# Recurrent stage of a two-layer mixer: PE's queue reordered, the query written to PSUM, the residual added by TensorE

## The chip, the cores and the metric

One Trainium2 chip, one core. The metric is the device time of one execution in microseconds. In this text PE is the matmul engine (TensorE), DVE is VectorE, ACT is ScalarE, POOL is GpSimd, SP is SyncE. PSUM is the accumulator memory of eight banks that PE writes and DVE and ACT read and write here; POOL works on SBUF.

## The reference

The whole program embeds 16 images of 64 patches, appends 128 text tokens to each (192 tokens of width 64), and runs attention, a mixture of eight experts, a recurrent fast-weight layer, and a last expert layer over half of the tokens, each with a residual. The change touches the recurrent layer alone, which runs over the 16 images as time, with the 192 tokens as batch and 8 heads of width 32:

```
o = layer_norm(x, ln_g, ln_b)
q, k, v, rk, rv, beta, rbeta = split(einsum('sbd,ed->sbe', o, slow_W))
q, k = sum_norm(elu(q)+1), sum_norm(elu(k)+1);  rk = softmax(rk)
def ff_step(W, (qt, kt, vt, bt)):
    W = W + (bt * (vt - W kt)) outer kt
    return W, W qt
def rec_step((R, h), (zt, kt, vt, bt)):
    q_rec = softmax(h)
    R = R + (bt * (vt - R kt)) outer kt
    h = zt + R q_rec
    return (R, h), h
out = x + einsum('sbe,de->sbd', hs, out_W)
```

## The kernel before

The matrices W and R are never stored. With u_j the update of step j and k_j its key, W k_t is the sum over j < t of (k_j . k_t) u_j, and W q_t the sum over j <= t of (k_j . q_t) u_j. The kernel keeps all keys (`KK`) and all updates (`UU`) of both memories; a row is 24 units (2 memories of 12) of 32 numbers in each of 128 partitions. Iteration t of the stage (t = 0 to 15, one per image) does four things:

- Update: the gram numbers k_j . k_t times -beta weigh the old updates (`weigh_values`, L1409, on DVE, two rows per chunk, or L459 on POOL for the oldest rows, `old_products`). PE adds them and the values up with the identity as weights (`sum_update`), into banks 5 and 6. ACT copies the sum to `UU` (L708, semaphore `u_evac`).
- Query: of the first memory it comes from the projection (`QE1`, POOL). Of the second it is the softmax of the state of t-1: DVE takes the maximum in PSUM (L1431) and subtracts it (L1432), ACT takes the exponential in place in `QE2` (L701), DVE adds up both queries (L1466) and copies `QE2` into PSUM as `query2` (L1469).
- Coefficients k_j . q_t: POOL multiplies for the first memory (L450), DVE for the second (L1419), DVE adds up both (L1422, L1425).
- Reading: the coefficients weigh the updates (L1409 again; the oldest rows on POOL, L469, `old_reading`), PE adds them up in bank 4 (`sum_reading`). This is the state h of step t. The reading product that contains the newest row waits for `u_evac`; POOL's L469 waits for `u_sum`, PE's signal that the update sum is complete.

Beside this, PE turns the state of t-1 (L738), ACT copies the turned state (L683, L685), PE multiplies with the output weights (`output_rows`), and DVE adds the result to the residual `h` (`add_out`, L1442). PE also projects image t+2 into banks 0 and 1 in two parts (`project`), between which ACT must empty the banks (`pre`, L661 to L673).

Each engine has its own instruction queue, written out by hand, and runs it strictly in order; semaphores tie the queues together. All matmuls carry line L734 and all transposes L738, since helpers issue them. A matmul of 384 float32 columns shows as two records in the trace. DVE's products for PE go through a ring of three buffers (`SUM_ROWS`).

How much there is to do grows with t: update chunks on DVE number 1, 1, 1, 1, 2, 2, 3, 3, 4, 4, 5, 5, 6, 6, 7 for t = 1 to 15, and reading chunks 1, 2, 1, 2, 2, 3, 3, 3, 3, 4, 4, 5, 5, 6, 6.

Of the kernel before, what the change touches and what calls it, by code (L numbers as in the profile page):

```python
# [6 lines left out]
ALU = mybir.AluOpType  # L7
# [5 lines left out]
D = 64  # L13
SEQ = GRID * GRID + 128
P = 128
# [13 lines left out]
def token_mixer_kernel(nc, x, txt, tok_W, tok_b, Wq, Wk, Wv, Wo, Wg, bg, W1, b1, W2, b2, slow_W, out_W,  # L29
                       ln_g, ln_b, wr, br, w1, fb1, w2, fb2, out):  # L30
    ctx = ExitStack()
    with ctx:
# [244 lines left out]
        state = ps[:, HS_BANK, 0:HALF_ROW].rearrange("p (u d) -> p u d", d=DH)  # L277

# [236 lines left out]
        def _(act):  # L515
# [171 lines left out]

            def state_out(t):
# [25 lines left out]
            transposed_state(IMAGES - 1)  # L714

# [16 lines left out]
        def _(pe):  # L732
# [268 lines left out]
            def project(t):  # L1001
# [3 lines left out]
                here, there = xT[:, SEQ * t:SEQ * t + P], xT[:, SEQ * t + P:SEQ * t + SEQ]  # L1005
                for b in range(2):
                    last = mm(ps[:, b, 0:3 * FEATURES], here, slowT[:, 3 * b:3 * b + 3, :])
                last.then_inc(proj_ready, 1)
                pe.wait_ge(raw_ready, 10 * t + 5)
                mm(ps[:, 0, 0:2 * FEATURES], here, slowT[:, 6:8, :])  # L1010
# [6 lines left out]
            def sum_update(t):  # L1017

                wait(pe, u_evac, t - 1)
                for c in range(update_chunks(t)):  # L1020
                    m = sums_before(t, False) + c
                    pe.wait_ge(prod_ready, m + 1)
                    for i in range(min(2, t - 2 * (c + old_chunks(t)))):
                        for half in range(2):
                            last = mm(ps[:, U_BANK + half, 0:HALF_ROW], ident[:, :],
                                      SUM_ROWS[m % 3][:, i, HALF_ROW * half:HALF_ROW * half + HALF_ROW],
                                      start=(c == 0 and i == 0), stop=False)
                    last.then_inc(summed, 1)
# [36 lines left out]
            def output_rows(t):  # L1065
# [5 lines left out]
                last.then_inc(hsT_ready, 1)  # L1071
                pe.wait_ge(hsT_evac, 2 * t + 2)
# [10 lines left out]
            project(0)  # L1083
            project(1)
            for t in range(IMAGES):
# [481 lines left out]
```

## Time and profile before

| | |
|---|---|
| median of 3 runs | 1038.29 us (1037.36 to 1039.47) |
| the profiled execution | 1039.49 us, span 1037.7 us |
| busy over the span | PE 80%, DVE 77%, POOL 49%, ACT 27% |
| the recurrent stage | 356 to 965 us of the span |
| mean granted clock of PE, whole span | 0.849 |

Busy shares are of the whole span; since each engine waits for others, the order of the queues matters as much as the work. "PEclk" in a row of stretches is the granted clock of PE as a share of full speed: 1.00 is 2.4 GHz, 0.50 is 1.2 GHz, and a number between is a mean of the two over the stretch. In a row in order of time, the bracket behind it tells how long its engine had been idle before, and on whom it waited.

### The profile page before, as it was taken

The page shows a single profiled execution, that of the slowest core. Times are in us where ns is not written, and L with a number is a line of the kernel's source. Part 1 is how long each engine was busy: PE and PEld are TensorE (multiplying, and loading weights), DVE is VectorE, ACT ScalarE, POOL GpSimd, SP SyncE. Part 2 cuts the span into 40 slices and gives each one's busy share as a digit, 9 for nine tenths or more (in the row PEclk, how much of TensorE's full clock was granted, in tenths as well). Part 3 has the DMA queues.
Part 4 walks back from the last instruction along what each step waited for, and adds up shares of the span by engine and source line. Part 5 has one row for each costly group of instructions (what it writes and reads, how often), then busy time and mean ns, then how long its engine had stood idle before and what let it go on. Part 6 is the DMA issues. An engine that isn't in the chain of part 4 may idle for free. (4 is left out here: it accounts for less than half of the span.)

```text
span 1037.7 us, 10759 instructions
## 1 busy us (share of the span) xinstructions
PE 833.9 (80%) x3674; PEld 514.8 (50%) x3674; DVE 798.8 (77%) x1077; ACT 282.2 (27%) x862; POOL 503.7 (49%) x201
## 2 busy tenths in 40 slices
PE   6989999857994368788998899897888797779483
PEld 6967777654442224444444454453445353335362
DVE  2457777564436647878999999999999999895787
ACT  0147666534442234322222201202020200000231
POOL 2000000010000055899999999998989797832101
PEclk9979999968998557878888898897979798989765
DMA  9300000000000000000000000000000000000001
GB/s 167 55 1 1 1 1 1 1 1 1 0 0 1 0 0 1 1 1 0 1 1 0 1 0 1 0 1 0 1 0 1 0 1 0 1 0 1 0 0 31
DMA packets 17619, 7.10 MB, mean 7 GB/s; under 512 B 10012, under 2 KB 17382, under 8 KB 17574
## 3 DMA queue, kind: packets, MB, share of 16 engines
q1 hardware_dynamic: 10950, 3.95, 2.3%
q10 hardware_dynamic: 6400, 2.41, 1.6%
q8 instruction: 28, 0.46, 0.2%
q0 software_dynamic: 224, 0.14, 0.2%
q14 instruction: 17, 0.14, 0.0%
HBM read 5.71 MB, written 0.79 MB: 6 GB/s over the span
## 5 line engine op out<-in xcount | busy, mean ns | idle before, releaser
L734 PE MATMUL ps<-prod,ident 128*128 128x384 f32 x752 | 293.1, 549 | 34.8 <-DVE prod L1409 34.6
L734 PEld LDWEIGHTS ps<-prod,ident 128*128 128x128 f32 x752 | 158.3, 215 | 177.7 <-issue 53.7
L442 POOL TENSOR_TENSOR prod<-keys 128x2304 f32<-128x2304 f32 (+2 forms) x45 | 203.3, 4530 | 2.0 <-DVE ps L1388 0.9
L1409 DVE TENSOR_TENSOR prod<-values,ps 128x1536 f32<-128x1536 f32 (+1 forms) x102 | 164.0, 1618 | 3.7 <-PE ps L734 3.1
L734 PE MATMUL ps<-slowT,xT 64*128 64x486 f32 (+3 forms) x224 | 96.1, 743 | 41.8 <-ACT beta L670 41.0
L450 POOL TENSOR_TENSOR prod<-keys,QE 128x1536 f32<-128x1536 f32 (+3 forms) x40 | 117.8, 2957 | 10.2 <-DVE ps L1422 10.1
L1388 DVE TENSOR_REDUCE ps<-prod 128x72 f32<-128x2304 f32 (+2 forms) x45 | 102.9, 2290 | 7.6 <-POOL prod L442 7.4
L412 POOL MEMSET expert_mask<- 128x3072 f32 x1 | 2.7, 2658 | 203.5 <-DVE h L1269 203.5
L433 POOL TENSOR_TENSOR keys<-exp_qk,relu_qk 128x384 f32<-128x384 f32 x16 | 16.0, 999 | 169.7 <-ACT beta L670 169.7
L734 PE MATMUL ps<-xn,ident 128*128 128x384 f32 x272 | 93.1, 490 | 0.7 <-POOL xn L459 0.7
L576 ACT ACTIVATE probs<-ps,negmax 128x192 f32<-128x192 f32 x192 | 78.2, 421 | 46.5 <-DVE negmax L1240 46.1
L1240 DVE TENSOR_REDUCE negmax<-ps 128x4 f32<-128x768 f32 x48 | 45.9, 957 | 38.3 <-PE ps L734 38.3
L734 PEld LDWEIGHTS ps<-slowT,xT 64*64 64x64 f32 (+1 forms) x224 | 32.1, 224 | 84.8 <-ACT beta L670 59.6
L469 POOL TENSOR_TENSOR xn<-values,coef_old 128x3072 f32<-128x3072 f32 (+1 forms) x13 | 56.9, 4374 | 33.5 <-DVE coef_old L1484 22.3
L734 PEld LDWEIGHTS ps<-xn,ident 128*128 128x128 f32 x272 | 52.4, 193 | 38.9 <-issue 2.6
L1419 DVE TENSOR_TENSOR prod<-keys,ps 128x1536 f32<-128x1536 f32 (+3 forms) x40 | 60.4, 1510 | 2.6
L1422 DVE TENSOR_REDUCE ps<-prod 128x48 f32<-128x1536 f32 (+3 forms) x40 | 60.5, 1514 | 0.0
L1425 DVE TENSOR_REDUCE ps<-prod 128x48 f32<-128x1536 f32 (+3 forms) x40 | 60.4, 1511 | 0.0
L708 ACT ACTIVATE values<-ps 128x768 f32<-128x768 f32 x15 | 12.2, 811 | 176.9 <-PE ps L734 176.9
L701 ACT ACTIVATE QE<-QE 128x384 f32<-128x384 f32 x15 | 7.8, 523 | 184.6 <-DVE QE L1432 184.6
L1326 DVE TENSOR_TENSOR hid<-hid,ps 128x512 f32<-128x512 f32 x48 | 30.8, 683 | 27.9 <-ACT hid L633 24.3
L734 PE MATMUL ps<-x_both,Qs 64*128 64x192 f32 x384 | 49.1, 372 | 2.0 <-ACT x_both L541 1.7
(205 smaller groups left out, 1333.0 us busy)
## 6 DMA issues: line engine op xcount, KB each, us to landing
pixels<-in_x_dram ACTq DMA_DIRECT2D x24, 64.0 KB, 8.0
pixels<-in_x_dram SPq DMA_DIRECT2D x24, 64.0 KB, 7.5
out_dram<-h SPq DMA_DIRECT2D x3, 256.0 KB, 2.6
W_raw<-in_L_ffn_W_dram SPq DMA_DIRECT2D x2, 256.0 KB, 10.6
h<-in_txt_dram ACTq DMA_DIRECT2D x2, 128.0 KB, 6.9
h<-in_txt_dram ACTq DMA_DIRECT2D x1, 256.0 KB, 9.5
W_sb<-in_L_ffn_W_dram SPq DMA_DIRECT2D x1, 256.0 KB, 11.7
tokW_raw<-in_L_tok_W_dram SPq DMA_DIRECT2D x1, 192.0 KB, 3.6
```

The lines of the kernel that those rows point to most:

```text
L442: pool.tensor_tensor(GRAM_ROWS[m % 2][:, 0:n, :], KK[:, 3 * c:3 * c + n, :], by_unit(KK[:, t, :], n), ALU.mult).then_inc(gram_prod, 1)
L450: pool.tensor_tensor(COEF1_ROWS[m % 2][:, 0:n, :], KK[:, 4 * c:4 * c + n, 0:HALF_ROW], by_unit(QE1[t % 2][:, :, :].rearrange("p u d -> p ( ...
L469: pool.tensor_tensor(FOUR_ROWS[:, 4 - n:4, :].rearrange("p t (r d) -> p t r d", d=DH), UU[:, 0:n, :].rearrange("p t (r d) -> p t r d", d=D ...
L576: act.activation(probs[e][:, k, :], ps[:, bank, col:col + SEQ], ACT.Exp, bias=negmax[e][:, k:k + 1], accum_out=rowsum[e][:, k:k + 1]).then ...
L734: return pe.matmul(o, lhsT, rhs, start=start, stop=stop)
L1240: dve.tensor_reduce(negmax[e][:, 4 * r:4 * r + 4].rearrange("p (g i) -> p g i", g=2), ps[:, bank:bank + 2, 0:2 * SEQ].rearrange("p g (i s) ...
L1326: dve.tensor_tensor(hid[e % 4], hid[e % 4], ps[:, 2 + e % 2, :], ALU.mult).then_inc(masked, 1)
L1388: dve.tensor_reduce(gram[:, 3 * c:3 * c + n, :], by_width(GRAM_ROWS[m % 2][:, 0:n, :]), axis=AXL.X, op=ALU.add)\
L1409: dve.tensor_tensor(by_width(SUM_ROWS[m % 3][:, 0:n, :]), by_width(UU[:, first:first + n, :]), over_width(weights[:, first:first + n, :]), ...
L1419: st.count(dve.tensor_tensor(to, k4, query2.unsqueeze(1).to_broadcast([P, n, 3, 4 * DH]), ALU.mult))
L1422: dve.tensor_reduce(c4[:, :, 0:UNITS], by_width(COEF1_ROWS[m % 2][:, 0:n, :]), axis=AXL.X, op=ALU.add)\
L1425: st.count(dve.tensor_reduce(c4[:, :, UNITS:BOTH], by_width(COEF2_ROWS[:, 0:n, :]), axis=AXL.X, op=ALU.add))
```

## The change

On PE, `sum_update` is cut into `sum_chunk` and `sum_end`, `project` into two functions, `output_rows` into the turning (`turn_state`) and the rest. The turning and the first part of the projection now stand behind the third update chunk, the output rows and the rest of the projection behind the fourth, and the end of the update sum (old rows, values) behind all of it. `output_rows` adds the residual `h` as a product with the identity, so that PSUM holds the finished rows. ACT copies these back to `h` (`rows_out`) in place of DVE's addition. In ACT's queue the copy of u now stands behind the copies of the turned state and behind all of `pre`. ACT writes the exponential of the state straight to `query2` in PSUM, and DVE's copy is gone; DVE reduces the second query there, later than before.

```diff
             for t in range(IMAGES):
                 if t:
                     act.wait_ge(soft_in, t)
-                    act.activation(QE2[:, :, :], QE2[:, :, :], ACT.Exp).then_inc(soft_exp, 1)
+                    act.activation(query2, QE2[:, :, :].rearrange("p (g u) d -> p g (u d)", g=3), ACT.Exp).then_inc(soft_exp, 1)
                     state_out(t - 1)
                 if t + 1 < IMAGES:
                     rk_softmax(t + 1)
                 if t:
-
+                    transposed_state(t - 1)
+                if t + 2 < IMAGES:
+                    pre(t + 2)
+                if t:
                     act.wait_ge(u_sum, t)
                     act.activation(UU[:, t, :].rearrange("p (b r) -> p b r", b=2), ps[:, U_BANK:U_BANK + 2, 0:HALF_ROW],
                                   ACT.Copy).then_inc(u_evac, 1)
-                    transposed_state(t - 1)
-                if t + 2 < IMAGES:
-                    pre(t + 2)
+                if t:
+                    rows_out(t - 1)
...
+            def rows_out(t):
+                act.wait_ge(mixo_ready, t + 1)
+                for s, tile, c in token_rows(t):
+                    act.activation(h[s, tile, :], ps[s, OUT_BANK, 3 * P + c:3 * P + c + D], ACT.Copy).then_inc(mixo_used, 1)
...
-                for o_, c0, c1 in parts:
+                for (o_, c0, c1), (s, tile, _) in zip(parts, token_rows(t)):
+                    mm(o_, ident[s, s], h[s, tile, :], stop=False)
                     for c in range(2):
-                        last = mm(o_, hsT[:, c, c0:c1], WoutT[:, c, :], start=(c == 0), stop=(c == 1))
+                        last = mm(o_, hsT[:, c, c0:c1], WoutT[:, c, :], start=False, stop=(c == 1))
                 last.then_inc(mixo_ready, 1)
...
             for t in range(IMAGES):
+                ahead = t + 2 < IMAGES
+                for c in range(3):
+                    sum_chunk(t, c)
                 if t:
-                    sum_update(t)
+                    turn_state(t - 1)
+                if ahead:
+                    project(t + 2)
+                sum_chunk(t, 3)
+                if t:
                     output_rows(t - 1)
-                if t + 2 < IMAGES:
-                    project(t + 2)
+                if ahead:
+                    project_rest(t + 2)
+                for c in range(4, update_chunks(t)):
+                    sum_chunk(t, c)
+                if t:
+                    sum_end(t)
                 sum_reading(t)
...
                 update_chunk(t, 1)
                 if more:
                     keys_in(t + 1)
+                dve.wait_ge(query_ready, t + 1)
                 if t:
                     soft(t - 1)
+                else:
+                    st.count(dve.memset(query2, 1.0))
+                st.count(dve.tensor_reduce(qsum[:, 0:UNITS], QE1[t % 2][:, :, :], axis=AXL.X, op=ALU.add))
+                if t:
+                    dve.wait_ge(soft_exp, t)
                 update_chunk(t, 2)
-                dve.wait_ge(query_ready, t + 1)
-                for memory, query_ in enumerate((QE1[t % 2], QE2)):
-                    if t and memory == 1:
-                        dve.wait_ge(soft_exp, t)
-                    st.count(dve.tensor_reduce(qsum[:, UNITS * memory:UNITS * memory + UNITS], query_[:, :, :], axis=AXL.X, op=ALU.add))
-                if t:
-                    dve.wait_ge(hs_ready, t)
-                st.count(dve.tensor_copy(query2, QE2[:, :, :].rearrange("p (g u) d -> p g (u d)", g=3)))
                 sums = st.n
                 if more:
                     keys(t + 1)
+                if t:
+                    dve.wait_ge(hs_ready, t)
                 dve.wait_ge(vec, sums)
                 dve.sem_inc(queries_summed, 1)
+                st.then(dve.tensor_reduce(qsum[:, UNITS:BOTH].rearrange("p (g u) -> p g u", g=3),
+                                          query2.rearrange("p g (u d) -> p g u d", d=DH), axis=AXL.X, op=ALU.add))
                 st.count(dve.reciprocal(qsum[:, :], qsum[:, :]))
...
-                if t:
-                    add_out(t - 1)
-            add_out(IMAGES - 1)
```

PE's queue in t=3, before; `xn` holds the old rows, `values` is the newest row, `hs` the state, `slowT` and `WoutT` the projection's and the output's weights:

```order
L734 MATMUL ps<-xn,ident 128x384 [waits old_prod]
L734 MATMUL ps<-xn,ident 128x384 x3
L734 MATMUL ps<-values,ident 128x384 [waits values_ready]
L734 MATMUL ps<-values,ident 128x384
L738 MATMUL ps<-ident,hs 128x128 [waits mixo_used,hs_ready]
L738 MATMUL ps<-ident,hs 128x128 x2
L734 MATMUL ps<-WoutT,hsT 128x64 [waits hsT_evac]
L734 MATMUL ps<-WoutT,hsT 128x64
L734 MATMUL ps<-WoutT,hsT 64x64 x2
L734 MATMUL ps<-slowT,xT 128x486 [waits raw_ready]
L734 MATMUL ps<-slowT,xT 128x486
L734 MATMUL ps<-slowT,xT 128x324 [waits raw_ready]
```

The end of the same part of PE's queue after the change, from the last output products on:

```order
L750 MATMUL ps<-WoutT,hsT 128x64 x2
L750 MATMUL ps<-h,ident 64x64
L750 MATMUL ps<-WoutT,hsT 64x64 x2
L750 MATMUL ps<-slowT,xT 128x324 [waits raw_ready]
L750 MATMUL ps<-slowT,xT 64x162
L750 MATMUL ps<-slowT,xT 64x486
L750 MATMUL ps<-slowT,xT 64x162
L750 MATMUL ps<-slowT,xT 64x486
L750 MATMUL ps<-xn,ident 128x384 [waits old_prod]
L750 MATMUL ps<-xn,ident 128x384 x3
L750 MATMUL ps<-values,ident 128x384 [waits values_ready]
L750 MATMUL ps<-values,ident 128x384
```

The old rows and the values, which stood ahead of the turning, now stand behind the whole projection.

DVE's queue in t=11 from the maximum of the state to the fourth update chunk, before:

```order
L1431 TENSOR_REDUCE top<-ps 128x12 [waits old_summed,summed]
L1432 TENSOR_TENSOR QE<-ps,top 128x384 [waits vec]
L1409 TENSOR_TENSOR prod<-values,ps 128x1536 [waits summed]
L1466 TENSOR_REDUCE qsum<-QE_1 128x12 [waits query_ready]
L1466 TENSOR_REDUCE qsum<-QE 128x12 [waits soft_exp]
L1469 COPY ps<-QE 128x3x128 [waits hs_ready]
L1378 TENSOR_REDUCE ksum<-keys 128x24 [waits query_ready,key_ready,rk_exp,keys_ready,vec]
L1379 RECIPROCAL ksum<-ksum 128x24 [waits vec]
L1475 RECIPROCAL qsum<-qsum 128x24 [waits vec]
L1409 TENSOR_TENSOR prod<-values,ps 128x1536 [waits summed]
```

The same place after the change:

```order
L1472 TENSOR_REDUCE top<-ps 128x12 [waits old_summed,summed,query_ready]
L1473 TENSOR_TENSOR QE<-ps,top 128x384 [waits vec]
L1494 TENSOR_REDUCE qsum<-QE_1 128x12
L1450 TENSOR_TENSOR prod<-values,ps 128x1536 [waits summed,soft_exp]
L1419 TENSOR_REDUCE ksum<-keys 128x24 [waits query_ready,key_ready,rk_exp,keys_ready,vec]
L1420 RECIPROCAL ksum<-ksum 128x24 [waits vec]
L1505 TENSOR_REDUCE qsum<-ps 128x12 [waits hs_ready,vec]
L1507 RECIPROCAL qsum<-qsum 128x24 [waits vec]
L1450 TENSOR_TENSOR prod<-values,ps 128x1536 [waits summed]
```

The copy is gone, the third update chunk now waits for the exponential, and the second query is reduced behind the key sums.

## Rows read from the trace of the kernel before

**Rows 1.** Busy time of each engine in the recurrent stage
```profile
core 0: us, PE busy (x) PEld busy (x) DVE busy (x) ACT busy (x) POOL busy (x), PEclk, DMA share, GB/s
356.00:965.00 609.00, 515.58 (x1484) 273.59 (x1484) 533.50 (x531) 112.75 (x304) 489.08 (x175) 0.85 0.00 0
```

**Rows 2.** Waits, 380 to 966 us: us in total, times, longest
```profile
POOL xn L469 <- DVE coef_old L1484: 22.3, 6, 6.7
...
DVE top L1431 <- PE ps L734: 20.0, 10, 5.3
...
DVE ps L1388 <- POOL prod L442: 7.4, 13, 1.2
```

**Rows 3.** In order of time, t=3: start, us, engine, line, [idle before <-releaser]
```profile
431.73 2.85 PE L734 MATMUL ps<-xn,ident 128*128 128x384 f32 x8 [0.29 <-POOL xn L459]
431.80 0.47 ACT L693 ACTIVATE hs<-ps 128x384 f32<-128x384 f32 x1
...
435.70 0.49 PE L738 MATMUL ps<-ident,hs 128*128 128x128 f32 x3
...
437.21 1.03 PE L734 MATMUL ps<-WoutT,hsT 128*128 128x64 f32 x8 [1.02 <-ACT hsT L685]
...
438.17 1.90 PE L734 MATMUL ps<-slowT,xT 64*128 64x486 f32 x4
...
440.03 1.75 DVE L1409 TENSOR_TENSOR prod<-values,ps 128x1536 f32<-128x1536 f32 x1
...
442.27 3.81 PE L734 MATMUL ps<-slowT,xT 64*128 64x324 f32 x10 [2.20 <-ACT beta L670]
...
454.15 0.56 DVE L1431 TENSOR_REDUCE top<-ps 128x12 f32<-128x384 f32 x1 [5.32 <-PE ps L734]
```

**Rows 4.** Busy time and granted clock, second half of t=3's projection
```profile
440.07:446.01 5.94, 3.74 (x11) 1.28 (x11) 5.87 (x8) 2.08 (x6) 5.94 (x3) 0.58 0.00 0
```

**Rows 5.** In order of time, t=1
```profile
393.51 0.47 ACT L693 ACTIVATE hs<-ps 128x384 f32<-128x384 f32 x1
...
395.24 0.81 ACT L708 ACTIVATE values<-ps 128x768 f32<-128x768 f32 x1 [0.85 <-PE ps L734]
...
399.22 1.75 DVE L1409 TENSOR_TENSOR prod<-values,ps 128x1536 f32<-128x1536 f32 x1
...
405.35 5.31 PE L734 MATMUL ps<-prod,ident 128*128 128x384 f32 x8
```

**Rows 6.** The maxima that end t=2, t=4 and t=5
```profile
430.19 0.56 DVE L1431 TENSOR_REDUCE top<-ps 128x12 f32<-128x384 f32 x1 [2.40 <-PE ps L734]
...
480.21 0.56 DVE L1431 TENSOR_REDUCE top<-ps 128x12 f32<-128x384 f32 x1 [1.71 <-PE ps L734]
...
508.32 0.56 DVE L1431 TENSOR_REDUCE top<-ps 128x12 f32<-128x384 f32 x1 [1.69 <-PE ps L734]
```

**Rows 7.** POOL's product of the old rows, t=8
```profile
589.96 5.38 POOL L469 TENSOR_TENSOR xn<-values,coef_old 128x3072 f32<-128x3072 f32 x1
```

**Rows 8.** PE's reading and the maximum that ends t=11
```profile
721.50 11.99 PE L734 MATMUL ps<-prod,ident 128*128 128x384 f32 x32
...
738.76 0.56 DVE L1431 TENSOR_REDUCE top<-ps 128x12 f32<-128x384 f32 x1 [1.08 <-PE ps L734]
```

**Rows 9.** In order of time, t=11, from the subtraction to the fourth chunk
```profile
690.99 0.56 DVE L1432 TENSOR_TENSOR QE<-ps,top 128x384 f32<-128x384 f32 x1
...
691.58 0.52 ACT L701 ACTIVATE QE<-QE 128x384 f32<-128x384 f32 x1 [17.41 <-DVE QE L1432]
...
694.05 0.55 DVE L1469 COPY ps<-QE 128x384 f32<-128x384 f32 x1
...
696.00 1.70 DVE L1409 TENSOR_TENSOR prod<-values,ps 128x1536 f32<-128x1536 f32 x1
```

**Rows 10.** DVE's addition of output rows, all of the stage
```profile
L1442 DVE TENSOR_TENSOR h<-h,ps 128x64 f32<-128x64 f32 (+1 forms) x32 | 6.3, 218 | 14.4 <-PE ps L734 13.6
```

**Rows 11.** In order of time, the readings of t=15
```profile
938.86 3.42 DVE L1409 TENSOR_TENSOR prod<-values,ps 128x1536 f32<-128x1536 f32 x2
...
940.96 15.75 PE L734 MATMUL ps<-prod,ident 128*128 128x384 f32 x48
```

More of the change, by code:

```diff
@@ L277, in token_mixer_kernel, with token_rows @@
         state = ps[:, HS_BANK, 0:HALF_ROW].rearrange("p (u d) -> p u d", d=DH)
+        def token_rows(t):
+            q = t // 2
+            if t % 2 == 0:
+                return (slice(0, P), 3 * q, 0), (slice(0, D), 3 * q + 1, D)
+            return (slice(D, P), 3 * q + 1, 0), (slice(0, P), 3 * q + 2, D)
         def bs(a, i):
@@ L1004, in project @@
                 wait(pe, raw_ready, 10 * t)
-                here, there = xT[:, SEQ * t:SEQ * t + P], xT[:, SEQ * t + P:SEQ * t + SEQ]
+                here = xT[:, SEQ * t:SEQ * t + P]
                 for b in range(2):
@@ L1008, in project, with project_rest @@
                 last.then_inc(proj_ready, 1)
+            def project_rest(t):
                 pe.wait_ge(raw_ready, 10 * t + 5)
+                here, there = xT[:, SEQ * t:SEQ * t + P], xT[:, SEQ * t + P:SEQ * t + SEQ]
                 mm(ps[:, 0, 0:2 * FEATURES], here, slowT[:, 6:8, :])
@@ L1015, in project, with sum_chunk, sum_end @@
                 last.then_inc(proj_ready, 1)
[L1017 to L1028, printed above, removed]
+            def sum_chunk(t, c):
+                if c >= update_chunks(t):
+                    return
+                if c == 0:
+                    wait(pe, u_evac, t - 1)
+                m = sums_before(t, False) + c
+                pe.wait_ge(prod_ready, m + 1)
+                for i in range(min(2, t - 2 * (c + old_chunks(t)))):
+                    for half in range(2):
+                        last = mm(ps[:, U_BANK + half, 0:HALF_ROW], ident[:, :],
+                                  SUM_ROWS[m % 3][:, i, HALF_ROW * half:HALF_ROW * half + HALF_ROW],
+                                  start=(c == 0 and i == 0), stop=False)
+                last.then_inc(summed, 1)
+            def sum_end(t):
                 if old_chunks(t):
@@ L1077, in output_rows @@
                     parts = ((o[D:P, 0:D], 0, D), (o[:, D:2 * D], D, SEQ))
[L1078 removed]
+                for (o_, c0, c1), (s, tile, _) in zip(parts, token_rows(t)):
+                    mm(o_, ident[s, s], h[s, tile, :], stop=False)
                     for c in range(2):
[L1080 removed]
+                        last = mm(o_, hsT[:, c, c0:c1], WoutT[:, c, :], start=False, stop=(c == 1))
                 last.then_inc(mixo_ready, 1)
[L1083 to L1084 removed]
+            for t in range(2):
+                project(t)
+                project_rest(t)
             for t in range(IMAGES):
+                ahead = t + 2 < IMAGES
+                for c in range(3):
+                    sum_chunk(t, c)
                 if t:
[L1087 to L1090 removed]
+                    turn_state(t - 1)
[3 more added lines that the diff above has]
+                if t:
+                    output_rows(t - 1)
+                if ahead:
[4 more added lines that the diff above has]
+                    sum_end(t)
                 sum_reading(t)
+            turn_state(IMAGES - 1)
             output_rows(IMAGES - 1)
@@ L1349, in _ @@
             dve.wait_ge(tr_evac_v, 6 + 3)
-            st.then(dve.memset(QE2[:, :, :], 1.0))
             def over_time(a, n):
```

14 lines of the change are left out of this document (3 added, 11 removed).

## The prediction

> **What bounds the kernel now.** I read the page's busy shares first, then the busy time of the recurrent stage alone, then its waits, then single iterations in order of time. The stage runs from 356 to 965 us of a span of 1037.7 us. In it PE is busy 515.6 us, DVE 533.5 us and POOL 489.1 us out of 609, at a mean granted clock of 0.85 [rows 1]: three engines are each within a fifth of full, so no single engine sets the time. What the waits show is who is late at which point [rows 2]. DVE waits 20.0 us in 10 iterations at the row maximum of the state (L1431) for PE to finish the reading sums, and 7.4 us for POOL's gram products. POOL waits 22.3 us in 6 iterations for DVE's `coef_old`. I call an iteration by its t and end it at the L1431 of the next one.
>
> The edit does two different things. It takes work off DVE (a copy and an addition), and it changes where in PE's queue the turning, the projection and the output rows stand. The second is the larger.
>
> **PE's queue.** In t=3 [rows 3] PE closes the update sum with the old rows and the values (431.73 to 435.70, 4.0), turns the state at 435.70, waits 1.02 us for ScalarE to copy it, writes the output rows, projects image 5 (438.17), waits 2.20 us for ScalarE to empty the banks, and does the rest of the projection in 3.81 us. Only at 446.01, where the stretch of [rows 4] ends, does it take the reading product whose making began at 440.03. DVE then has nothing to do until 454.15, after 5.32 us of idling. The two waits, 3.2 us, stand in each iteration up to t=13, and the stretch in which PE was held like this had a granted clock of 0.58, that is mostly the lower level, 1.2 GHz [rows 4].
>
> After the change PE turns the state as soon as it is copied out (431.80 + 0.47 = 432.3), then projects: 0.49 + 1.90, to 434.7. ScalarE copies the turned state meanwhile, so the output rows follow at once: 1.03 for 8 records, and the two added identity products are 4 records more, 0.5, to 436.2. ScalarE frees the projection banks 2.2 after 434.7, at 436.9. The rest takes 3.81 as in the row, or about half of it at full clock: 438.8 to 440.7. Then the old rows and the values, 4.0: 442.8 to 444.7. PE is then free 1.3 to 3.2 us before 446.01, and with it goes part of the wait at L1431.
>
> The price is in the same queue: u, the sum of the update, is now complete behind the projection. ScalarE copies it (0.81 [rows 5]) and only then may DVE make the reading product that contains the newest row. In t=3 that is the first one: it begins at 443.6 to 445.5, where it began at 440.03. In t=1 it is the first one too: the copy was at 395.24 and the product at 399.22 [rows 5]; the same sum (without old rows, so 1.45 for the values instead of 4.0) from the state's copy at 394.0 gives 403.6 to 405.6. In all other iterations the newest row is in a later reading product, and the copy is in time.
>
> - t=1: the product is 4.4 to 6.4 us later, but PE could not have read it before 405.35, and it needs the reading's 5.3 after that in both cases, if the product's 1.75 is over by then: the maximum moves by +0.3 to +2.3. I take +1.2.
> - t=3: DVE's own work from the product to the maximum is 454.15 - 5.32 - 440.03 = 8.8, so the maximum comes at 452.4 to 454.3, or up to 456.2 if PE reads at the lower clock throughout: -1.8 to +2.1. I take +0.3, near the middle.
> - t=2, 4 and 5: DVE waited 2.40, 1.71 and 1.69 at L1431 [rows 6]. PE reaches the reading 2 to 3 us sooner, DVE arrives no earlier (its savings below are nil here), so what goes is the wait: 1.5 + 1.7 + 1.6 = -4.8, with 0 and the whole 5.8 as ends.
> - t=6 to 8: DVE hardly waits at L1431, and POOL runs nearly without a gap, for instance L469 at 589.96 with no idle time before it [rows 7]. L469 also needs u complete. By the sum above u is complete 15.7 to 19 us after the maximum, when PE has two or three chunks ahead of the turning: so at 590 to 592 in t=8 and not later than 2 us after POOL's turn in t=6. POOL is therefore not relieved and may be held up to 2 us in each. I take -0.5 for the three, with ends -2.5 and +4.
> - t=11 to 13: PE finishes the projection at 721.5 and reads for 12 us without a pause, products of which the first had been ready since its rest of the projection began, and DVE waits 1.08 at the end [rows 8]. The reading now starts with its product, so these waits go: -0.8 each, -2.4.
>
> **DVE's work.** In t=7 to 15, where a third update chunk exists, DVE spends from the subtraction to the next chunk 696.00 - 690.99 = 5.01 [rows 9]: subtraction, chunk and two reductions 3.06 (to 694.05), of which the chunk is 1.66 (1.75 less an overlap of 0.09) and a reduction 0.47; then copy, key sums and reciprocals 1.95, of which the copy is 0.58, the key sums 0.99 and the rest 0.38. Now: subtraction 0.47; query reduction, and the wait for ScalarE's exp, which began at 691.58 and takes 0.52, so 0.69 together; chunk 1.66; key sums 0.99; reciprocal 0.22; the second reduction with a wait for its own result 0.59; reciprocal 0.16. That is 4.8, a gain of 0.2 and not the 0.55 of the copy, because the chunk that covered the exp has gone behind it. Without a third chunk (t=1 to 6) DVE already waited for the exponential of the keys, the copy ran inside that wait, and the second reduction is now exposed: +0.3 for each, which is in the values above. The addition of the output rows costs 6.3 us in 32 pieces [rows 10], 0.4 per iteration. It stands ahead of L1431, so it counts only where DVE is late there: t=9 and 10 (-0.3 beyond the 0.2) and partly 11 to 13. Together: t=9 and 10 -1.0; t=11 to 13 -0.6; t=14 -0.2, where PE's tail of old rows stays.
>
> The Trainium skill, "ScalarE: Activation LUTs", section "Step-by-step: what each stage is for", calls PSUM the faster destination for an ACTIVATE. No row of before has one into PSUM; if it held, the exposed exp would shrink by a tenth of a microsecond at most and the sum would stay.
>
> **The end.** In t=15 there is no projection. PE began reading at 940.96, behind the turning and the wait for its copy, though the product was begun at 938.86 and needs 1.75 [rows 11]; with DVE's 0.2 that is -0.5. After the last state, two identity products (0.5) and ScalarE's two copies with a hand-over to DVE replace two additions of 0.48: +0.5. The square root's table load moves behind them and is still covered by 6 us of DVE's work.
>
> Sum: +1.2 +0.3 -4.8 -0.5 -2.4 -1.0 -0.6 -0.2 -0.5 +0.5 = -8.0. The profiled execution took 1039.49, so 1031.5. Its time stands 1.2 above the median, 1038.29, as large as the spread of the runs; I leave the forecast at 1031.5.
>
> **TensorE's clock** is the open cost. In t=3 the clock fell where PE waited for others [rows 4], and a chunk that takes 2.85 at full clock takes 5.4 at half. The new queue closes the gaps inside the projection and opens one ahead of the reading, 1 to 5 us long. Bounds: the lower clock disappears from the readings (t=1 to 6 gain 1 to 2 each more), or it moves onto their start (1 to 2.5 lost each where PE was the late one). The Trainium skill, "TensorE: Matmul & The Clock Gate", section "HAM oscillation — how this bites in real kernels", says that an engine that waits between bursts starts each burst throttled and loses half of the throttled time. The falls in rows 4 agree. By that rule alone the reading would start slow in every iteration; that is the first rival.
>
> **The rivals.**
> 1. Slower: u behind the projection. Place: L1409's first product in t=1 and 3, and POOL's L469 in t=6 and 8. It decides if the projection's rest and the reading run at the lower clock, so that u is complete later than 17 us after the maximum in t=6 and 8. Then t=1 +2.3, t=3 +2.1, t=6 to 8 +4.0, t=2, 4 and 5 only -2, the rest -3: +3.4, about 1043. For it: PE is already at half clock in this part. Against: the waits that brought it there are what the change removes. Chance 0.15.
> 2. No change: three engines are near full, and what PE and DVE gain turns up as waits for POOL (L1388, 7.4 us already) and for PE's tail. Then t=2, 4 and 5 bring 2 in all and the rest cancels t=1 and 3: 1037.5. For it: POOL without gaps in t=6 to 10. Against: POOL itself waits 22.3 for `coef_old`, which comes sooner. Chance 0.16.
> 3. Much faster: PE stays at full clock in the readings, and nearly all of the 20.0 at L1431 goes together with waits of POOL behind it: another 6 or 7, 1025. Chance 0.12.
> The forecast has 0.57, with its own range 1028 to 1035.5.
>
> A measurement of this kernel tells 0.2% (2.1 us) from no change. Faster: the forecast (0.57), rival 3 (0.12), less a little for the forecast's upper edge: 0.68. Same: 0.16. Slower: 0.16. The range reaches from rival 3 to beyond rival 2 and leaves out most of rival 1: 1024.5 to 1040.
>
> **What would show it.** The waits of DVE at the maximum fall from 20.0 to about 10 us, with t=4 and 5 near zero. ScalarE's copy of u in t=3 lands at 443 to 446 on this time axis, and DVE shows a new wait of 4 to 6 us at the reading product in t=1 and t=3. The query reduction on DVE is followed by a wait of 0.1 to 0.2 in every iteration. PE's waits for ScalarE in the projection shrink from 2.2 to under 1 us. I am wrong if t=2, 4 and 5 are not shorter, if POOL's L469 begins to wait for PE in t=6 and 8, or if the granted clock of the stage falls below 0.85.

## The result

The changed kernel takes 1030.82 us (median of 4 runs, 1026.27 to 1032.68) against 1038.57 us before; the ratio is 0.992, 95% interval 0.989 to 0.994. Twelve more runs in a second series gave 1032.23 against 1036.75, ratio 0.996 (0.994 to 0.998). The forecast, 1031.5 us and faster, holds. Its sum of -8.0 lies on the first comparison (-7.8) and is 3.5 too large for the second (-4.5).

The profiled run is the fastest of the four, 1026.27 us, with a span of 1024.4, and the profiled run of before was the slowest of its own. So the two traces are 13 us apart where the medians are 8 apart, and one row of busy time for the stage shows that the work is nearly the same (the counterpart of rows 1):

```profile
core 0: us, PE busy (x) PEld busy (x) DVE busy (x) ACT busy (x) POOL busy (x), PEclk, DMA share, GB/s
354.00:952.00 598.00, 502.27 (x1547) 269.45 (x1547) 521.41 (x484) 117.88 (x333) 488.89 (x175) 0.90 0.00 0
```

DVE has 12 us less to do, PE's granted clock is 0.90 in place of 0.85, and POOL has what it had. The waits of the stage, 380 to 960 us (us in total, times, longest; the counterpart of rows 2), say who is late now:

```profile
POOL xn L476 <- DVE coef_old L1516: 22.8, 6, 7.6
POOL xn L476 <- PE ps L750: 16.7, 4, 11.2
...
DVE ps L1429 <- POOL prod L449: 8.8, 11, 3.7
PE ps L750 <- ACT beta L677: 8.3, 9, 2.2
DVE ksum L1419 <- ACT keys L685: 6.2, 6, 1.0
...
DVE prod L1450 <- ACT values L724: 6.1, 2, 5.1
DVE top L1472 <- PE ps L750: 5.7, 5, 2.9
```

The wait at the maximum fell from 20.0 to 5.7 us. Two waits are new: DVE for u (L1450 for L724) and DVE for the exponential of the keys (L1419, 1.03 us in each of t=1 to 6). Three of POOL's waits on PE are new too: L476 waits 1.68, 1.34 and 2.43 us for u in t=6, 7 and 8 (the 16.7 also contain 11.2 of t=15, which was there before).

t=3 of the changed kernel in order of time, the same iteration as in rows 3 (start, us, then engine, line and in brackets the idle time before):

```profile
427.99 0.47 ACT L706 ACTIVATE hs<-ps 128x384 f32<-128x384 f32 x1
...
428.52 0.55 PE L754 MATMUL ps<-ident,hs 128*128 128x128 f32 x3 [1.42 <-ACT hs L706]
...
429.00 1.90 PE L750 MATMUL ps<-slowT,xT 64*128 64x486 f32 x4
...
433.09 2.06 PE L750 MATMUL ps<-slowT,xT 64*128 64x324 f32 x10 [0.76 <-ACT beta L677]
...
435.08 2.85 PE L750 MATMUL ps<-xn,ident 128*128 128x384 f32 x8
...
437.76 1.45 PE L750 MATMUL ps<-values,ident 128*128 128x384 f32 x4
...
439.25 0.81 ACT L724 ACTIVATE values<-ps 128x768 f32<-128x768 f32 x1 [1.68 <-PE ps L750]
...
440.25 1.75 DVE L1450 TENSOR_TENSOR prod<-values,ps 128x1536 f32<-128x1536 f32 x1 [3.62 <-issue]
...
449.38 0.56 DVE L1472 TENSOR_REDUCE top<-ps 128x12 f32<-128x384 f32 x1 [0.62 <-PE ps L750]
```

The wait inside the projection is 0.76 instead of 2.20, and its rest runs at the upper clock (2.06 instead of 3.81 for the same 10 records). The copy of u stands behind it all and ends at 440.06; DVE's product starts 0.19 later, after 3.62 of idling (the trace names no releaser for it and writes `issue`), and the wait at the maximum has gone from 5.32 to 0.62. The wait has moved ahead of the reading's first product. In t=1 it stands in the same place:

```profile
403.35 1.75 DVE L1450 TENSOR_TENSOR prod<-values,ps 128x1536 f32<-128x1536 f32 x1 [5.12 <-ACT values L724]
```

**Where the time went, by iteration.** The table gives the length of each iteration, from one start of the maximum row (L1431, after L1472) to the next, of each profiled run. Each is one execution.

| t | before | changed | changed, again | orders only | query only | residual only | u early | best |
|---|---|---|---|---|---|---|---|---|
| up to the first maximum | 391.9 | 390.5 | 393.6 | 390.8 | 389.5 | 392.3 | 390.0 | 392.7 |
| 1 | 18.80 | 19.49 | 19.49 | 20.97 | 17.64 | 16.75 | 15.03 | 15.03 |
| 2 | 19.49 | 16.43 | 16.42 | 17.92 | 19.30 | 20.22 | 16.43 | 16.43 |
| 3 | 23.96 | 22.94 | 26.07 | 24.18 | 23.92 | 23.33 | 23.25 | 21.54 |
| 4, 5 | 54.2 | 50.4 | 51.1 | 51.3 | 54.1 | 56.0 | 49.9 | 49.9 |
| 6, 7 | 63.5 | 61.8 | 61.8 | 62.1 | 63.4 | 65.3 | 61.8 | 61.8 |
| 8 | 36.68 | 38.46 | 38.45 | 38.65 | 36.27 | 37.86 | 35.83 | 35.83 |
| 9, 10 | 82.0 | 80.8 | 80.8 | 82.0 | 81.4 | 81.4 | 80.8 | 80.8 |
| 11, 12 | 100.7 | 98.2 | 98.2 | 98.9 | 98.4 | 100.7 | 98.2 | 97.4 |
| 13 | 55.90 | 55.54 | 55.55 | 57.49 | 55.65 | 55.91 | 57.24 | 54.23 |
| 14 | 60.73 | 60.83 | 60.83 | 60.72 | 60.48 | 60.73 | 60.83 | 57.77 |
| 1 to 14 | 515.9 | 504.8 | 508.6 | 514.2 | 510.6 | 518.1 | 499.3 | 490.7 |
| from t=15 | 130.0 | 129.1 | 128.7 | 129.9 | 129.8 | 130.2 | 130.5 | 129.0 |

From t=6 on the two traces of the changed kernel agree within 0.02 us. The row up to the first maximum holds all that runs ahead of the stage and t=0, where the columns differ in a few instructions at most; it varies by 4 us. In t=1 to 5 the same code varies by some us too. So the late iterations can be compared to a tenth, and the early ones only with the clock beside them.

One late iteration is an exception, t=13. Its code is the same in the changed kernel and in "u early", and it took 55.54 and 57.24 us, with a wait at the maximum that ends it of 1.18 and 2.88. PE's lower clock covers 3.4 us of it in the first and 10.2 in the second, and there it lies on the last chunks, which PE reads while DVE waits; the chunk ahead of the old rows, in the changed kernel and then in u early:

```profile
826.37 2.85 PE L750 MATMUL ps<-prod,ident 128*128 128x384 f32 x8 [2.18 <-DVE prod L1450]
```

```profile
818.57 4.31 PE L757 MATMUL ps<-prod,ident 128*128 128x384 f32 x8 [2.17 <-DVE prod L1460]
```

In "orders only", with its 57.5, the same chunk takes 4.54. So 1.7 us of t=13 belong to the clock of a single run and not to an edit.

### The profile page after: what moved, and what is told of

Read it like the earlier page. It is cut to its first block, busy times and chain, and to the rows that moved or that the text cites. A ratio compares the mean times of both kernels' runs of the same rounds, so it can differ in the third digit from the quotient of the medians.

```text
span 1024.4 us, 10889 instructions
## 1 busy us (share of the span) xinstructions
PE 814.8 (80%) x3738; PEld 506.6 (49%) x3738; DVE 785.1 (77%) x1029; ACT 289.0 (28%) x894; POOL 503.6 (49%) x201
## 4 chain that ended last, share of the span: by engine, by line
DVE 29%; PE 9%; POOL 9%; issue 9%; ACT 2%; DVEq 1%; ACTq 0%; POOLq 0%
PE ps L750 9%; POOL prod L449 6%; DVE prod L1460 5%; DVE ps L1463 5%; DVE ps L1466 5%; DVE prod L1450 4%; POOL xn L476 3%; DVE ps L1429 2%; DVE over L1561 1%; DVE tie L1555 1%; DVE ksum L1419 1%; DVE QE L1473 1%; PE ps L754 1%; ACT hs L706 1%; DVE top L1472 1%
## 5 line engine op out<-in xcount | busy, mean ns | idle before, releaser
L750 PE MATMUL ps<-prod,ident 128*128 128x384 f32 x752 | 281.7, 528 | 73.0 <-DVE prod L1450 73.0
L750 PEld LDWEIGHTS ps<-prod,ident 128*128 128x128 f32 x752 | 149.5, 205 | 202.3 <-issue 71.6
L1450 DVE TENSOR_TENSOR prod<-values,ps 128x1536 f32<-128x1536 f32 (+1 forms) x102 | 164.1, 1620 | 13.2 <-ACT values L724 6.1
L750 PE MATMUL ps<-xn,ident 128*128 128x384 f32 x272 | 100.5, 520 | 0.7 <-POOL xn L476 0.7
L750 PE MATMUL ps<-slowT,xT 64*128 64x486 f32 (+3 forms) x224 | 78.2, 608 | 19.3 <-ACT beta L677 18.4
L750 PEld LDWEIGHTS ps<-xn,ident 128*128 128x128 f32 x272 | 54.9, 205 | 48.8 <-issue 17.2
L714 ACT ACTIVATE ps<-QE 128x384 f32<-128x384 f32 x15 | 7.4, 495 | 250.1 <-DVE QE L1473 250.1
L476 POOL TENSOR_TENSOR xn<-values,coef_old 128x3072 f32<-128x3072 f32 (+1 forms) x13 | 56.9, 4373 | 39.5 <-DVE coef_old L1516 22.8
L1463 DVE TENSOR_REDUCE ps<-prod 128x48 f32<-128x1536 f32 (+3 forms) x40 | 60.5, 1513 | 0.0
L750 PEld LDWEIGHTS ps<-slowT,xT 64*64 64x64 f32 (+1 forms) x224 | 27.0, 185 | 48.4 <-ACT beta L677 26.5
L640 ACT ACTIVATE hid<-ps,b1T 128x512 f32<-128x512 f32 x48 | 30.3, 685 | 37.8 <-PE ps L750 37.6
```

Of the source, the lines that this page charges most:

```text
L476: pool.tensor_tensor(FOUR_ROWS[:, 4 - n:4, :].rearrange("p t (r d) -> p t r d", d=DH), UU[:, 0:n, :].rearrange("p t (r d) -> p t r d", d=D ...
L750: return pe.matmul(o, lhsT, rhs, start=start, stop=stop)
L1450: dve.tensor_tensor(by_width(SUM_ROWS[m % 3][:, 0:n, :]), by_width(UU[:, first:first + n, :]), over_width(weights[:, first:first + n, :]), ...
L1463: dve.tensor_reduce(c4[:, :, 0:UNITS], by_width(COEF1_ROWS[m % 2][:, 0:n, :]), axis=AXL.X, op=ALU.add)\
```

## The experiments

Ratios are to the kernel before, run on the same chip. The experiments ran on three chips, so where one is set against the changed kernel, the gain of each over the kernel before of its own series is taken (the changed kernel: 7.8 and 4.5 us), and the difference has two ends. The edits are cut to their main lines; `...` marks what is left out.

**The changed kernel again.** No edit.

> The changed kernel once more, as the measure for the three parts run beside it. All theories: 0.989 to 0.994 of before, 1026 to 1033 us, with a granted clock of 0.87 to 0.89 where before has 0.85.

1032.23 us (12 runs, 1028.73 to 1036.97), ratio 0.996 (0.994 to 0.998), clock 0.879 in the profiled run. The ratio is worse than any of the theories gave. Of the whole span's difference to the first trace, 6.5 us, 3.1 lie ahead of the first maximum and 3.1 in t=3.

**The orders of the queues alone.** Shown against the changed kernel:

```diff
  # PE and ScalarE as in the changed kernel, but
-                    act.activation(query2, QE2[:, :, :].rearrange("p (g u) d -> p g (u d)", g=3), ACT.Exp).then_inc(soft_exp, 1)
+                    act.activation(QE2[:, :, :], QE2[:, :, :], ACT.Exp).then_inc(soft_exp, 1)
-                    mm(o_, ident[s, s], h[s, tile, :], stop=False)
-                    rows_out(t - 1)
  # DVE as before
```

> The orders of PE's and ScalarE's queues from the changed kernel alone; the query still goes through SBUF and DVE's copy, and DVE still adds the output rows. Theory A (the queue brings the gain by taking 3.2 us of waits per iteration out of PE's path): -6 to -9 us, the waits at the row maximum fall from 20 to about 6 us, and the wait for u at the reading product stands in t=1 and 3 (about 5 and 4 us). Theory B (the gain is DVE's work that was removed): within 2 us of before. Theory C (three engines near full, the parts only pay together): -2 to -4.

1035.98 us (12 runs), ratio 0.999 (0.997 to 1.001). Theory A fell in its size: the waits at the maximum did fall to 5.9 us as expected, but the time did not follow. Its own waits (us in total, times, longest) show where they went:

```profile
DVE ps L1413 <- POOL prod L442: 9.4, 13, 3.3
DVE prod L1434 <- ACT values L711: 9.2, 3, 6.8
DVE top L1456 <- PE ps L734: 5.9, 4, 2.6
DVE prod L1434 <- issue: 5.8, 1, 5.8
```

DVE now waits 15.0 us at the reading product, 9.2 and 5.8, of which 6.8 in t=1 and 5.8 in t=3 are for u. So DVE has about as much new waiting there as the 14 us that went from the maximum. By iterations: -2.9 in t=4 and 5, -1.6 in t=2, -1.8 in t=11 and 12, and against that +2.2 in t=1, +2.0 in t=8 and +1.6 in t=13 (the last goes with the clock, as above).

**The query's way to PSUM and DVE's order alone.** Shown against the kernel before:

```diff
-                    act.activation(QE2[:, :, :], QE2[:, :, :], ACT.Exp).then_inc(soft_exp, 1)
+                    act.activation(query2, QE2[:, :, :].rearrange("p (g u) d -> p g (u d)", g=3), ACT.Exp).then_inc(soft_exp, 1)
-                st.count(dve.tensor_copy(query2, QE2[:, :, :].rearrange("p (g u) d -> p g (u d)", g=3)))
  # and DVE's order from the changed kernel; PE's queue as before
```

> The exponential written straight to PSUM and DVE's new order alone; the queues of PE and of the output rows as before. Theory A: 0.2 us less per iteration from t=7 on, 0.3 more for t=1 to 6 or hidden in the wait at the maximum: -1.5 to +1 us. Theory B: a copy of 0.55 us less in 15 iterations, -5 to -8 us.

1033.85 us (12 runs), ratio 0.997 (0.995 to 0.999), -2.9 us: between the theories. From the subtraction to the next chunk in t=11 DVE now takes 690.75 - 686.01 = 4.74 us, where rows 9 have 5.01:

```profile
686.01 0.56 DVE L1431 TENSOR_TENSOR QE<-ps,top 128x384 f32<-128x384 f32 x1
...
687.12 1.76 DVE L1408 TENSOR_TENSOR prod<-values,ps 128x1536 f32<-128x1536 f32 x1
688.80 0.95 DVE L1377 TENSOR_REDUCE ksum<-keys 128x24 f32<-128x768 f32 x1
...
690.00 0.49 DVE L1474 TENSOR_REDUCE qsum<-ps 128x12 f32<-128x384 f32 x1
...
690.75 1.70 DVE L1408 TENSOR_TENSOR prod<-values,ps 128x1536 f32<-128x1536 f32 x1
```

That is 0.27 and not 0.2, and t=7, 9 and 10 are 0.3 shorter each. t=11 and 12 are 2.3 us shorter together; the wait at the maximum that ended t=11 before (rows 8) is not there in this run, where PE's lower clock covers 6.8 us of t=11 and not 13.7. The order brings a gain in the same two iterations (1.8 us), and all parts together bring 2.5 there, so the two do not add up.

**The residual alone.** Shown against the kernel before:

```diff
+                    mm(o_, ident[s, s], h[s, tile, :], stop=False)
...
+                    act.activation(h[s, tile, :], ps[s, OUT_BANK, 3 * P + c:3 * P + c + D], ACT.Copy).then_inc(mixo_used, 1)
-                    dve.tensor_tensor(h[s, tile, :], h[s, tile, :], ps[s, OUT_BANK, 3 * P + c:3 * P + c + D], ALU.add)\
-                       .then_inc(mixo_used, 1)
```

> The residual by an identity product on PE and two ScalarE copies alone, all else as before. Theory A: 0.5 us more on PE per iteration where PE is late (t=1 to 6, 11 to 13), 0.4 less on DVE where DVE is late (t=7 to 10): -1 to +3 us, and +0.5 at the end. Theory B: 6.3 us of DVE work less, -4 to -6 us.

1042.81 us (11 runs), ratio 1.005 (1.003 to 1.007), +6 us, twice what I had allowed. The stage of the profiled run has +2.2 of it: -0.2 and -0.4 in t=9 and 10, where DVE is the late one, and +0.7, +1.1, +0.7, +2.0 and +1.2 in t=2, 4, 5, 6 and 8. DVE waits 6.9 us at the products' ring, where it waited 3.1 before, and 22.7 at the maximum. The two traces are only 3.2 us apart as a whole, since the profiled run of before lay 2.7 above the median of this series. The rest of the 6 us is not located, and why DVE waits longer at the ring was not followed further.

**The orders and the query, with DVE's addition kept.** Shown against the changed kernel:

```diff
-                    mm(o_, ident[s, s], h[s, tile, :], stop=False)
...
-                    rows_out(t - 1)
...
+                    add_out(t - 1)   # on DVE, as before
```

> The changed kernel, but DVE adds the output rows as before, so only the queue orders and the query's new way are in. The residual alone, on PE's old order, cost 6 us (iterations 1.0 to 2.1 us longer in t=4, 6, 8 and others where PE was late). Theory A (with the new order PE has the half microsecond to spare, and DVE's 0.3 to 0.4 us count where DVE is late): t=7, 9, 10, 11 each 0.3 longer than in the changed kernel, 1 to 3 us slower in all. Rival (the residual on PE costs in the new order too): 1 to 3 us faster than the changed kernel, by iterations 2 to 6.

1034.12 us (10 runs), ratio 0.996 (0.994 to 0.998). The changed kernel has 0.992 and 0.996 in its two series, so by whole times the residual brings 2.9 us or costs 0.4, and they do not decide between the theories. The iterations do: this kernel is 0.38, 0.26, 0.25, 0.25, 0.38 and 0.21 us longer than the changed one in t=6 to 11, where the clock hardly shows, as theory A had it. In these six iterations the residual costs 2.9 us in the old queues and brings 1.7 in the new ones.

**u early.** For t=1 to 10 the update sum is closed ahead of the projection's rest, and ScalarE copies u between the halves of `pre`:

```diff
+                early = 0 < t and t + 2 < IMAGES and update_chunks(t) <= 4
+                if early:
+                    sum_end(t)
                 if ahead:
                     project_rest(t + 2)
                 for c in range(4, update_chunks(t)):
                     sum_chunk(t, c)
-                if t:
+                if t and not early:
                     sum_end(t)
```

> The changed kernel, but for t=1 to 10 PE completes the update sum ahead of the rest of the projection, and ScalarE copies u between the two halves of its part. Same work. Theory A (u behind the projection costs the changed kernel about 5 us at the reading product in t=1, 3.6 in t=3 and 3.7 through POOL's old reading in t=8, partly hidden): 2 to 5 us faster than the changed kernel, the wait at the reading product in t=1 and 3 below 2 us, POOL's wait for PE in t=8 gone and iteration 8 shorter by 2 to 3 us. Rival (these waits only stand where PE's reading would be awaited anyway): within 1 us of the changed kernel.

1022.06 us (4 runs, 1020.08 to 1023.25), ratio 0.987 (0.985 to 0.989). It gains 14.4 us, so 7 to 10 more than the changed kernel: theory A holds and is too small. In order of time, t=1 and then t=3:

```profile
397.45 0.81 ACT L726 ACTIVATE values<-ps 128x768 f32<-128x768 f32 x1 [0.82 <-PE ps L757]
...
398.35 1.75 DVE L1460 TENSOR_TENSOR prod<-values,ps 128x1536 f32<-128x1536 f32 x1 [0.65 <-ACT values L726]
...
431.31 2.06 PE L757 MATMUL ps<-slowT,xT 64*128 64x324 f32 x10
...
431.42 0.81 ACT L726 ACTIVATE values<-ps 128x768 f32<-128x768 f32 x1 [3.39 <-PE ps L757]
432.42 1.75 DVE L1460 TENSOR_TENSOR prod<-values,ps 128x1536 f32<-128x1536 f32 x1 [0.81 <-DVE ps L1529]
```

The waits of 5.12 and 3.62 at the reading product are 0.65 and 0.81. In t=8 POOL's old reading no longer waits for PE; of the changed kernel and of u early:

```profile
581.89 5.37 POOL L476 TENSOR_TENSOR xn<-values,coef_old 128x3072 f32<-128x3072 f32 x1 [2.43 <-PE ps L750]
...
592.30 2.56 DVE L1429 TENSOR_REDUCE ps<-prod 128x72 f32<-128x2304 f32 x1 [3.72 <-POOL prod L449]
```

```profile
574.07 5.37 POOL L476 TENSOR_TENSOR xn<-values,coef_old 128x3072 f32<-128x3072 f32 x1 [0.39 <-DVE coef_old L1526]
```

t=8 went from 38.46 to 35.83. By iterations the gain over the first trace of the changed kernel is 4.5 us in t=1 and 2.6 in t=8; t=3 (23.25) lies between the two traces of the changed kernel.

**u early in t=1 and 3 alone.** Shown against u early; the same line stands in PE's queue and in ScalarE's:

```diff
-                early = 0 < t and t + 2 < IMAGES and update_chunks(t) <= 4
+                early = t in (1, 3)
```

> As u_early, but in t=1 and t=3 alone. Theory A: t=1 and 3 together 1 to 2.5 us shorter than in the changed kernel, iteration 8 unchanged. Rival: within 0.5 us, since PE's reading cannot start before the rest of the projection is done.

1023.84 us (6 runs), ratio 0.988 (0.986 to 0.990). Iteration 8 is unchanged, 38.52. t=1 and 3 are 5.8 us shorter than in the first trace of the changed kernel and 8.9 shorter than in the second, where 1 to 2.5 were expected. The kernel gains 12.6 us over before, so most of what u early brings comes from these two iterations.

**Old rows of the reading ahead of its last chunk (t=8 to 15)**

```diff
+                    if old and first and c == chunks - 1:
+                        old_rows()          # first = t >= 8; they stood behind the loop
```

> The changed kernel, but from t=8 on PE adds POOL's old rows ahead of the last reading chunk instead of behind it. Same work. Theory A (what is left of the wait at the maximum in t=12 to 14, and 22 us of ScalarE waiting at the end, is PE's tail of 16 records, 5.3 us, behind the last product): the wait at the maximum falls from 2.94 us in t=14 to zero and from 0.7 and 1.2 in t=12 and 13 to zero: 3 to 5 us faster than the changed kernel. Rival (DVE or POOL is as late): within 1 us.

1030.02 us (6 runs), ratio 0.994 (0.992 to 0.996). A gain of 6.5 us, between the 4.5 and 7.8 of the changed kernel: the 3 to 5 us of theory A are not there, and no difference is shown by whole times. t=12 and 13 are 0.8 and 1.3 shorter, t=14 not at all: its wait of 2.94 stayed, because PE had all 16 records to do after the last chunk but one, and because it read that chunk late:

```profile
889.22 4.47 PE L750 MATMUL ps<-prod,ident 128*128 128x384 f32 x8 [2.18 <-DVE prod L1462]
893.48 5.43 PE L750 MATMUL ps<-xn,ident 128*128 128x384 f32 x16
```

The chunk took 4.47 us here and 2.85 in the changed kernel, so about 1.6 of the 2.94 are an effect of the clock (an estimate from these two rows), and the move itself was not tested cleanly in t=14.

The same run shows how far the early part can slip: its t=3, whose code is that of the changed kernel, took 29.82 us, with a wait of 9.2 for u.

**Filler matmuls ahead of each reading**

```diff
+                if t and ahead:
+                    pe.wait_ge(raw_ready, 10 * (t + 2) + 10)
+                    for i in range(4):
+                        mm(ps[:, i % 2, 0:HALF_ROW], ident[:, :], KK[:, t, 0:HALF_ROW])
```

> The changed kernel with 4 more matmuls of 384 columns (8 records, 2.8 us at full clock) in PE's gap ahead of each reading, into the emptied projection banks; their result is not used. Theory A (PE's clock falls in that gap and the reading starts at half clock, but DVE and POOL set the time from t=5 on): granted clock of the stage up, time within -1.5 to +3 us of the changed kernel, the spread of its runs smaller. Rival (the clock sets the time of the changed kernel): 2 to 5 us faster.

1034.06 us (12 runs), ratio 0.997 (0.996 to 0.999), a gain of 2.4, so 2 to 5 us slower than the changed kernel. Its spread did not shrink (1029.65 to 1038.85). The clock did rise. The stretch of t=8 to t=13 in the filler kernel, then in the changed one (columns as in rows 1):

```profile
568.61:841.58 272.97, 237.01 (x771) 130.32 (x771) 260.47 (x222) 44.33 (x126) 252.62 (x81) 0.99 0.00 1
```

```profile
561.54:834.51 272.97, 231.76 (x723) 126.91 (x723) 260.45 (x221) 44.34 (x126) 254.09 (x83) 0.94 0.00 1
```

The clock went from 0.94 to 0.99 and the six iterations took 272.97 us in both. So in t=8 to 13 of this trace of the changed kernel PE's clock costs nothing. In t=1 to 5 the filler stands where PE is awaited and can cost: t=2 is 3.5 longer.

**Best: u early, and the old rows spread over PE's gaps**

```diff
+                    if spread and c >= 2:           # spread = t >= 8
+                        if c == 2:
+                            pe.wait_ge(old_read, olds_before(t + 1))
+                        for _ in range(-(-len(left) // (chunks - c))):
+                            last = old_row(left.pop(0))
```

> u_early (the update sum ahead of the projection's rest for t=1 to 10), and from t=8 on the old rows of the reading are spread over PE's gaps ahead of the third and later reading chunks. Ahead of the last chunk alone they took 0.8 and 1.3 off t=12 and 13 and nothing off t=14, where PE still had all 16 records to do after the product before last. Theory A: the waits at the maximum in t=12, 13 and 14 (0.7, 1.2 and 2.9) go to near zero: 3 to 5 us faster than u_early, 1017 to 1020 us. Rival (POOL's old product lands too late for the third chunk in some iterations, and PE waits there): within 1 us of u_early.

1013.86 us (6 runs, 1010.07 to 1016.89), ratio 0.976 (0.973 to 0.978), a gain of 25.2 us, 17 to 21 more than the changed kernel and 11 more than u early, where 3 to 5 were expected. One old row now stands ahead of each late chunk, in t=14:

```profile
866.03 1.45 PE L757 MATMUL ps<-xn,ident 128*128 128x384 f32 x4
867.32 2.74 PE L757 MATMUL ps<-prod,ident 128*128 128x384 f32 x8
869.90 1.45 PE L757 MATMUL ps<-xn,ident 128*128 128x384 f32 x4
```

t=14 is 57.77 where the kernels without spread rows have 60.5 to 60.8, and t=13 is 54.23. Over u early t=11 to 14 bring 6.9 us, of which 1.7 in t=13 are the clock of that trace. Of the rest, 1.7 us lie in t=3, whose code is the same, and 1.5 behind the last maximum; neither was forecast.

**Best, with DVE's addition.** Shown against best:

```diff
-                    mm(o_, ident[s, s], h[s, tile, :], stop=False)
...
-                    rows_out(t - 1)
...
+                    add_out(t - 1)   # on DVE, as before
```

> best, with DVE adding the output rows again. Theory A: with u early and the old rows spread DVE is the late one in nearly all iterations from t=6 on, so its 0.3 to 0.4 us each count: 2 to 4 us slower than best. Rival: PE or POOL is as late, within 1 us.

1017.91 us (5 runs), ratio 0.980 (0.978 to 0.983): the residual on PE and ScalarE is worth 4 us here, as theory A had it.

## Why the prediction was right

Point by point, against the first trace and, behind a stroke, the second:

- **t=1, late u**: taken as +1.2, measured +0.7 / +0.7. The product started 12.84 us behind the maximum, 404.7 on the axis of before. The working gave 403.6 to 405.6, but its own pieces (394.0 + 0.49 + 1.90 + 2.2, then 1.9 to 3.8, 1.45 and 0.81) add up to 402.7 to 404.6, so the time lies at their upper end.
- **t=3**: taken as +0.3 with ends -1.8 and +2.1, measured -1.0 / +2.1. The same code met the upper end in one run and came halfway to the lower one in the other. What decides is PE's clock during the rest of the projection and the end of the update sum. In the second run these took 3.80 and 5.5 us at a granted clock of 0.50 and 0.74, in the first 2.06 and 4.1 us at 1.00; the 3.1 us between them are the difference of the two iterations. The second run:

```profile
436.19 3.80 PE L750 MATMUL ps<-slowT,xT 64*128 64x324 f32 x10 [0.76 <-ACT beta L677]
...
439.93 4.24 PE L750 MATMUL ps<-xn,ident 128*128 128x384 f32 x8
...
445.49 0.81 ACT L724 ACTIVATE values<-ps 128x768 f32<-128x768 f32 x1 [3.07 <-PE ps L750]
...
446.48 1.75 DVE L1450 TENSOR_TENSOR prod<-values,ps 128x1536 f32<-128x1536 f32 x1 [6.76 <-issue]
```

- **t=2, 4, 5**: taken as -4.8, with all of the waits, 5.8, as one end; measured -6.8 / -6.2, beyond it. The step that was too small: the waits at the maximum were not the only ones. In t=4 DVE also waited 1.35 us at the products' ring, and in t=2 its own work had 0.5 us of waiting for POOL. The working also had u in time everywhere but in t=1 and 3; in t=4 DVE waited 1.0 us for it.
- **t=6 to 8**: taken as -0.5, measured +0.1 / +0.1. The mechanism of the first rival is real: POOL waited 1.68, 1.34 and 2.43 for u in t=6, 7 and 8, and in t=8 DVE waited 3.72 for POOL. POOL's product began 17.6 us after the maximum in t=6 and 20.4 in t=8, where the rival asked for more than 17 and the working had at most 19. Its price was 1.8 in t=8; t=6 and 7 were 0.2 and 1.5 shorter all the same. I had written that such a wait in t=6 and 8 would prove me wrong. By that sign this step of the working failed, and what t=7 gained hid it. The other condition of that rival, a lower granted clock in the stage, was not met in the profiled run: 0.90, and 0.88 in the second, where before had 0.85.
- **t=9, 10**: -1.0 against -1.2. **t=11 to 13**: -3.0 against -2.9. Here I gave 2.4 of it to PE's queue. The orders alone bring 1.8 in t=11 and 12, the query alone 2.3, and all together 2.5; so the sum is not a sum of causes.
- **t=14**: -0.2 against +0.1. **The end**: nothing against -0.9 / -1.3.
- **DVE's order**: 4.8 us from the subtraction to the next chunk was forecast and 4.74 measured (t=11, query alone). The exposed second reduction was there: 431.18 - 426.97 = 4.21 in t=3 from the subtraction to the coefficients, against 3.77 before, so +0.4 for +0.3. The reason given, that DVE already waited for the exponential of the keys in t=1 to 6, does not hold for before, where the key sums followed the copy without a wait; the wait of 1.03 appears once the copy is gone.

Of the other signs named, the waits at the maximum fell further than to 10 us (5.7), the new wait at the reading product was 5.1 in t=1 and 3.6 or 6.8 in t=3 for the 4 to 6, and the stage's clock rose.

So the iterations' sum was -11.0 in the first run and -7.3 in the second, around the -8.0; in the first run t=2 to 5 and the end brought more than their terms, and t=6 to 8 less. The number is right partly by luck: the comparison of medians in the second series gives -4.5, and nearly identical code up to the first maximum alone spreads by 5 us over thirteen traces.

What was wrong in the reasoning is the weight of the parts. I wrote that the queue's order is the larger part. Run alone it brings 0.8 us, the query 2.9, the residual costs 6.1, and all three together bring 4.5 on the same chip, where the sum of the parts would be +2.4. It is in the new queues that the residual pays; whether the orders do that or the query's way was not separated. The orders' own gain is eaten by u, which they move behind the projection. That was the price named in the working, and its place was right. The size was not: with u early the kernel is 7 to 10 us faster. I had counted 1.5 for t=1 and 3, because I set the late u against the wait at the maximum in these two iterations and not against what the iterations would be with neither wait: t=1 takes 15.03 us with u early, 18.80 before.

**The exponential** took 495 ns on average into PSUM (L714) and 523 into SBUF. The Trainium skill, page "ScalarE: Activation LUTs", section "Step-by-step: what each stage is for", calls PSUM the destination of lower latency for ScalarE. The traces agree, by 0.03 us.

**TensorE's clock**: I held it to be the open cost, worth up to 2.5 us in an iteration. In t=3 it was worth more (22.94, 26.07 and 29.82 us with 3.4, 10.2 and 20.5 us at the lower level). In t=8 to 13 it was worth nothing between the changed kernel and the filler kernel: 0.94 or 0.99 over six iterations of the same length. In t=13 of u early, where it fell on the chunks that DVE waits for, it was worth 1.7 us. The Trainium skill, page "TensorE: Matmul & The Clock Gate", section "HAM oscillation — how this bites in real kernels", counts half of all throttled time as lost. By that rule the filler kernel should have gained in t=8 to 13. It gained 0.00; here the rule holds only where PE is the late one.

## What to carry to other kernels

When work is moved forward in an in-order queue, list what it is moved ahead of, and who waits for that; here the sum that was left behind fed another engine, and putting it back ahead of half of the moved work gained 7 to 10 us, where the change itself gained 4.5 to 7.8. A wait that disappears at one point is a gain only if the chain has no other wait of its length: measure the length of the iteration, not the wait. Parts of a change can have opposite signs alone and pay together, so a part is to be judged in the order of queues in which it will stand.

## What was not expected of the hardware

The time up to the first maximum, whose code differs at most in a few instructions of t=0, was 388.7 to 393.6 us in thirteen traces, and t=3 took 22.94, 26.07 and 29.82 us in three runs whose code up to there is the same (the changed kernel twice, and the one with the old rows moved in t=8 to 15), with PE's lower clock covering 3.4, 10.2 and 20.5 us of it. In t=6 to 11 these three agree within 0.05 us, at 3.4 to 6.8 us of the lower clock in each. The filler kernel has the same lengths in t=9 to 13 with none of it. In t=13 the same code took 1.7 us more when 10.2 us of the lower clock reached into PE's last chunks. Such a chunk took 4.3 to 4.5 us in place of 2.85. So in these traces the granted clock matters only where PE is the engine that others wait for. What decides where the lower clock falls stays open.
